# Two-layer transformer on one core: minima passes spread over whole attention groups, causal corners selected on GpSimd, banks of the first passes reassigned, new order at the head and the second projections

**Trace summary.** The page is one execution under the profiler, slowest core; times in us unless marked ns, Lnnn a source line. Parts: engine busy times, 40 slices in busy tenths (PEclk is TensorE's granted clock), DMA queues, the critical chain, the costliest instruction groups (busy, mean ns, idle before and its releaser), DMA issues. The chain is left out here.

```text
span 759.2 us, 11865 instructions
## 1 busy us (share of the span) xinstructions
PE 702.5 (93%) x4438; PEld 516.1 (68%) x4438; DVE 583.7 (77%) x1086; ACT 381.5 (50%) x795; POOL 189.1 (25%) x202
## 2 busy tenths in 40 slices
PE   5999999899999899999999789998987889999997
PEld 2788878788888788787788668786744443434335
DVE  7578998889998789988899995556566867767603
ACT  1465554465553555553655534426431346665673
POOL 8003411343211234113221115607044600000000
PEclk7899999999999999999999999999999999999999
DMA  5010010100010100000000007102989000000001
GB/s 211 28 33 1 1 36 2 47 13 1 2 35 1 60 1 1 1 1 1 1 1 1 0 1 193 30 1 83 206 188 188 3 3 2 2 2 2 2 1 56
DMA packets 14105, 27.38 MB, mean 36 GB/s; under 512 B 1832, under 2 KB 6952, under 8 KB 13920
## 3 DMA queue, kind: packets, MB, share of 16 engines
q1 hardware_dynamic: 13616, 24.25, 12.3%
q0 software_dynamic: 432, 2.36, 1.5%
HBM read 24.66 MB, written 4.21 MB: 38 GB/s over the span
## 5 line engine op out<-in xcount | busy, mean ns | idle before, releaser
L862 ACT ACTIVATE pth<-ps 128x512 fp32r<-128x512 f32 x144 | 82.8, 597 | 89.3 <-PE ps L1458 68.5
L848 ACT ACTIVATE prob<-ps,nmin 128x128 f32<-128x128 f32 (+7 forms) x128 | 94.0, 742 | 47.8 <-DVE nmin L1096 47.3
L1232 DVE TENSOR_REDUCE low<-ps 128x1 f32<-128x512 f32 (+3 forms) x192 | 94.4, 548 | 25.4 <-PE ps L1345 25.1
L970 ACT ACTIVATE pt<-ps 128x512 f32<-128x512 f32 (+3 forms) x192 | 85.6, 495 | 54.7 <-PE ps L1345 53.8
L1055 DVE SCALAR_TENSOR_TENSOR w<-hit,lut_sb,w 128x576 f32<-128x576 bf16 x128 | 110.0, 859 | 1.5
L1107 DVE TENSOR_TENSOR ptl<-ps,pth 128x512 fp32r<-128x512 f32 x144 | 95.6, 681 | 15.2 <-ACT pth L862 15.0
L691 POOL CAST oh<-on 128x512 fp32r<-128x512 f32 x32 | 27.3, 854 | 321.1 <-DVE on L1116 321.1
L1096 DVE TENSOR_REDUCE nmin<-ps 128x1 f32<-128x640 f32 (+6 forms) x88 | 88.7, 1018 | 10.2 <-PE ps L1345 9.9
L1458 PE MATMUL ps<-ident,prob 128*128 128x128 f32 x576 | 81.7, 274 | 2.6 <-DVE ptl L1107 2.3
L1458 PEld LDWEIGHTS ps<-ident,prob 128*128 128x128 f32 x576 | 66.2, 140 | 14.3 <-DVE ptl L1107 6.9
L1345 PE MATMUL ps<-pth,vh 128*128 128x512 f32 x144 | 64.2, 446 | 3.9 <-DVE ptl L1107 2.4
(11 more groups left out here) (222 smaller groups left out, 1572.5 us busy)
## 6 DMA issues: line engine op xcount, KB each, us to landing
qs<-scratch SPq DMA_DIRECT2D x24, 128.0 KB, 8.8
ks<-scratch SPq DMA_DIRECT2D x24, 128.0 KB, 9.5
wq_st<-wqk SPq DMA_DIRECT2D x4, 640.0 KB, 4.0
idx_st<-idx SPq DMA_DIRECT2D x4, 576.0 KB, 4.4
wo_st<-wo SPq DMA_DIRECT2D x4, 512.0 KB, 3.3
share<-shares SPq DMA_DIRECT2D x4, 512.0 KB, 7.5
acc<-x SPq DMA_DIRECT2D x2, 512.0 KB, 4.5
w_st<-w SPq DMA_DIRECT2D x1, 1024.0 KB, 6.0
```

The costliest lines, as they stand in the source:

```text
L848: ins = act.activation(probabilities(i, h), unit_scores(i, h0)[:, k, :, :], ACT.Exp, scale=-1.0, bias=nmin[:, i % 2, h:h + 1], accum_out=s ...
L862: act.activation(pth[:, b % PT_RING, :], src, ACT.Copy).then_inc(tr_h, 1)
L970: act.activation(pt1[:, n % PT1_RING, 0:q1 - q0], ps[:, n % AHEAD, 0:q1 - q0], ACT.Exp, scale=-1.0).then_inc(b_e, 1)
L1232: dve.tensor_reduce(dst, ps[:, bank:bank + -(-width // BANK), :].rearrange("p b n -> p (b n)")[:, 0:width], AX_X, ALU.min).then_inc(a_min, 1)
```

**Old kernel.**

| what | value |
|---|---|
| median of 3 runs (lowest, highest) | 764.5 us (761.51, 765.0) |
| the profiled execution, its time and its span | 761.09 us, 759.2 us |
| busy share of the span: PE, DVE, ACT, POOL | 93%, 77%, 50%, 25% |
| granted TensorE clock, 0 to 20 us and 20 to 40 us | 0.78 and 0.88 |
| TensorE waits for the minima (DVE low), 553 to 610 us | 8.9 us in 5 waits, longest 2.7 |
| TensorE waits for the bf16 input (ACT xb), 495 to 553 us | 3.1 us in 1 wait |
| corner selection on GpSimd, 128x128 bf16 or f32 | 292 ns |

**Task.**

```python
q, k, v = split_heads(x @ w_q), split_heads(x @ w_k), split_heads(x @ w_v)
scores = einsum('bhqd,bhkd->bhqk', q, k) * scale
scores = where(tril(ones), scores, -inf)
attn = einsum('bhqk,bhkd->bhqd', softmax(scores), v)
...
xb = flat.astype(bfloat16)                 # mixture of 8 experts, top 2
he = sigmoid(xb @ wg) * (xb @ wu)          # every expert, width 176
routed = (comb[:, :, None] * (he @ wd)).sum(axis=1)
return x + attn @ w_o + shared_out + routed
```

**Change tried.**

- Second attention: the first passes of groups 1 to 3 no longer end at unit 34 of the group before; they run without a gap over the units 0 to 37, 38 to 84 and 85 to 132 of all 192 units, weighted by width. The turn that moves a group's minima into rows stands 4 units after its last pass (units 42, 89 and 137; before, 37 of each group). The group's own scores are issued 3 units before its first unit (at 45, 93 and 141).
- Its causal corners: the mask matmul of the second scores (128 of them) goes, with the tile `maskt`. GpSimd sets the corner of the exponentials to zero instead, one instruction for the 4 heads of a quad, and the 8 diagonal quads of a group are weighed 2 units later than before.
- First passes of group 0: they begin with the first expert tile and not the fifth, have three places after each down-projection pair of the first half and not two, and their banks are assigned one by one from what is open at each place, with waits for the banks that are taken instead of for all passes.
- Second projections: other banks, and the middle and last parts, the second transposes and the input's second half in another order.
- Head: 18 matmuls and 6 more behind the first transposes (14 before), the second transposes after two projections (one before), and GpSimd splits the first weights only once the first half of the normalised input is there.

```diff
+        LATE = 2
         OT_AFTER = (HALF_DONE[0] + 1) * HG + 3
 
+        def is_diagonal(j, c):
+
+            return j * P >= c * BANK
+
+        DIAGONALS = [n for n, (j, c) in enumerate(QUADS) if is_diagonal(j, c)]
+        WEIGH_AT = [n * HG + HG - 1 + (LATE if n in DIAGONALS else 0) for n in range(NQ)]
+
+        def weighs_at(g, u):
+
+            before = [(g - 1, n) for n in range(NQ) if g > 0 and WEIGH_AT[n] == NU + u]
+            return before + [(g, n) for n in range(NQ) if WEIGH_AT[n] == u]
...
-        PASS_END, ROWS_AT, O_AT = 34, 37, 5
-
-        def pass_beside(u):
-
-            width = [key_chunks(n // HG)[c][1] for n, c in PASS]
-
-            def done(k):
-                return sum(sum(width[:m + 1]) * PASS_END <= k * sum(width) for m in range(len(PASS)))
-            return PASS[done(u):done(u + 1)]
+        PASS_ENDS, ROWS_LATE, O_AT = (0, 38, 85, 133), 5, 5
+        FIXED_COST = 120
+
+        def pass_units():
+
+            unit = [FIXED_COST + query_cols(*QUADS[u // HG])[1] - query_cols(*QUADS[u // HG])[0] for u in range(NU)] * G1
+            entry = [FIXED_COST + key_chunks(n // HG)[c][1] for n, c in PASS]
+            at = {}
+            for g in range(1, G1):
+                u, end = PASS_ENDS[g - 1], PASS_ENDS[g]
+                for k in range(len(PASS)):
+                    while sum(entry[:k + 1]) * sum(unit[PASS_ENDS[g - 1]:end]) > sum(entry) * sum(unit[PASS_ENDS[g - 1]:u + 1]):
+                        u += 1
+                    at.setdefault(u, []).append(("P", g, *PASS[k]))
+            return at
+
+        PASS_AT = pass_units()
 
         def turns_beside(g, u):
 
-            t = []
-            if g < G1 - 1:
-                t += [("P", g + 1, n, c) for n, c in pass_beside(u)]
-                t += [("R", g + 1)] if u == ROWS_AT else []
+            t = list(PASS_AT.get(g * NU + u, []))
+            t += [("R", r) for r in range(1, G1) if PASS_ENDS[r] - 1 + ROWS_LATE == g * NU + u]
...
-        STACK_LATE = 4
         PLACES = [p for half in range(HALVES) for p in [("H", half, it) for it in range(XT)]
                   + [("D", half, pair) for pair in range(2 * half, 2 * half + 2)]]
-        ROOM = {p: (p[0] == "H" and p[1:] >= (0, STACK_LATE)) + 2 * (p[:2] == ("D", 0)) for p in PLACES}
+        ROOM = {p: 1 if p[0] == "H" else 3 if p[:2] == ("D", 0) else 0 for p in PLACES}
...
+        OPEN_AT = 2
+
+        def open_banks(p):
+
+            if p[0] == "D":
+                return (0, 1, 2, 3, 4, 5) if p[2] % 2 == 0 else (2, 3, 4, 5)
+            if p[2] < OPEN_AT:
+                return (5, 6, 7) if p[1] == 0 else (4, 5)
+            return (4, 5, 6, 7) if p[2] < XT - OPEN_AT else (4, 5)
+
+        def first_banks():
+
+            last, banks = [-1] * 8, []
+            for k in range(len(PASS)):
+                bank = min(open_banks(PLACE_OF[k]), key=lambda b: last[b])
+                last[bank] = k
+                banks.append(bank)
+            return banks
+
+        FIRST_BANKS = first_banks()
...
-        WARM = 14
+        WARM = (18, 6)
+        SECOND_AT = 2
...
+        BANKS1 = (4, 5, 6, 7, 0, 1, 4, 5, 2, 3, 6, 7)
+        BANK1_USER = {}
+        for c_, b_ in enumerate(BANKS1):
+            same = [m for m in range(c_) if BANKS1[m] == b_]
+            if same and CHUNKS1[same[-1]] in QK1:
+                BANK1_USER[c_] = QK1.index(CHUNKS1[same[-1]]) + 1
 
         def chunk1_bank(c):
-            return (4 + c) % 8
+            return BANKS1[c]
+
+        MIDDLE_AFTER = {2 * KT - 1: (0, 1), 2 * KT: (2,), 2 * KT + 1: (3,)}
+        for c_ in range(2 * KT + 1, 2 * KT * HALVES):
+            MIDDLE_AFTER[CHUNKS1.index(QK1[c_])] = (c_ - 1,)
+        MIDDLE_AFTER[CHUNKS1.index(V1[VCHUNKS // 2])] = (2 * KT * HALVES - 1,)
...
+            pool.wait_ge(s_xn, TT // 2)
             for piece in range(QK_PIECES):
                 split_qk(0, piece)
+            pool.wait_ge(s_xn, TT)
             split_wv(0)
...
-            for g in range(2, G1):
-                group_values(g)
+            def keep_causal(g, quad):
+
+                first = g * NU + quad * HG
+                pool.wait_ge(b_e, first + HG)
+                slots = pt1[:, first % PT1_RING:first % PT1_RING + HG, 0:P]
+                pool.affine_select(out=slots, in_=slots, compare_op=ALU.is_ge, fill=0.0, base=0,
+                                   pattern=[[0, HG], [1, P]], channel_multiplier=-1).then_inc(b_m, 1)
+
+            for g in range(G1):
+                for k, quad in enumerate(DIAGONALS):
+                    keep_causal(g, quad)
+                    if k == 1 and PAIR <= g + 1 < G1:
+                        group_values(g + 1)
...
-                if c > 0 and CHUNKS1[c - 1] in QK1:
-
-                    middle_part(QK1.index(CHUNKS1[c - 1]))
+                if c == 2 * KT - 1:
+                    large_input(1, 1)
+                for k in MIDDLE_AFTER.get(c, ()):
+                    middle_part(k)
+                if c == 2 * KT:
+                    rounded_input(1)
...
-                if c >= 1:
+                if c == 1:
+                    transposed(1, 1)
+                if c % (2 * KT) > 0:
                     last_part(c - 1)
-            last_part(2 * KT * HALVES - 1)
+                if c % (2 * KT) == 2 * KT - 1:
+                    last_part(c)
...
+            keep_clock(WARM[0])
             transpose_input(0, 0)
+            keep_clock(WARM[1])
...
-                if c == 1:
+                if c == SECOND_AT:
...
+                if c in BANK1_USER:
+                    pe.wait_ge(p1_diff, BANK1_USER[c])
+                elif c > 2 * KT and BANKS1[c] in XT_BANKS[1][KT:]:
                     pe.wait_ge(s_xb, 2 * KT)
-                if c >= 8:
-                    pe.wait_ge(p1_diff, c - 7)
...
-                    if half > 0 and it == 0:
-                        pe.wait_ge(a_min, first_done(("H", 0), ("D", 0)))
-                        pe.wait_ge(x_add, 2 * half)
+                    if it < 2 and held(("H", half, it), 2 * (n % 2), 2 * (n % 2) + 1):
+                        pe.wait_ge(a_min, held(("H", half, it), 2 * (n % 2), 2 * (n % 2) + 1))
+                    if it == OPEN_AT:
+                        pe.wait_ge(*((s_combt, 1) if half == 0 else (x_add, 2 * half)))
...
-                pe.wait_ge(a_min, first_done(*[("H", b) for b in range(half + 1)], *[("D", b) for b in range(half)]))
                 for pair in range(2 * half, 2 * half + 2):
                     if pair >= 2:
                         pe.wait_ge(x_add, pair - 1)
+                    if held(("D", half, pair), 6 + pair % 2):
+                        pe.wait_ge(a_min, held(("D", half, pair), 6 + pair % 2))
...
-                diagonal = q0 == j * P
-                ins = mm(ps[:, n % AHEAD, 0:q1 - q0], ks[:, g * HG + h, j * P:(j + 1) * P],
-                         qs[:, g * HG + h, q0:q1], True, not diagonal)
-                if diagonal:
-                    ins = mm(ps[:, n % AHEAD, 0:P], identb[:], maskt[:], False, True)
-                ins.then_inc(b_s, 1)
+                mm(ps[:, n % AHEAD, 0:q1 - q0], ks[:, g * HG + h, j * P:(j + 1) * P],
+                   qs[:, g * HG + h, q0:q1], True, True).then_inc(b_s, 1)
...
+                if quad in DIAGONALS:
+                    pe.wait_ge(b_m, g * len(DIAGONALS) + DIAGONALS.index(quad) + 1)
...
-                    if u % HG == HG - 1:
-                        weigh(g, u // HG)
-
+                    for group_, quad in weighs_at(g, u):
+                        weigh(group_, quad)
+            for group_, quad in weighs_at(G1, 0) + weighs_at(G1, 1):
+                weigh(group_, quad)
```

More of the change, by code:

```diff
@@ L220, in two_layers @@
         maskb = keep.tile("maskb", [P, P], BF16)
-        maskt = keep.tile("maskt", [P, P], BF16)
         stats = keep.tile("stats", [P, TT, 6], F32)
@@ L374, in two_layers @@
         b_s, b_e, b_v, b_o, b_att = (sem("b_" + n) for n in ("s", "e", "v", "o", "att"))
+        b_m = sem("b_m")
         s_vz, s_vg, s_ones = sem("s_vz"), sem("s_vg"), sem("s_ones")
@@ L496, in two_layers, with held @@
         PLACE_OF = {k: p for p, entries in BESIDE.items() for k in entries}
+        OPEN_AT = 2
[13 more added lines that the diff above has]
+        FIRST_BANKS = first_banks()
         def first_bank(k):
-            return 4 + k % 4 if PLACE_OF[k][0] == "H" else k % 4
-        def first_done(*phases):
-            return sum(len(BESIDE[p]) for p in PLACES if p[:2] in phases)
+            return FIRST_BANKS[k]
+        def held(place, *banks):
+            return max([0] + [k + 1 for k in range(len(PASS)) if PLACES.index(PLACE_OF[k]) < PLACES.index(place)
+                              and FIRST_BANKS[k] in banks])
         def held_before(k):
-            same = [m for m in range(k) if PLACE_OF[m][:2] == PLACE_OF[k][:2] and first_bank(m) == first_bank(k)]
-            return max(same) + 1 if same else 0
+            return max([0] + [m + 1 for m in range(k) if FIRST_BANKS[m] == FIRST_BANKS[k]])
         O1_BANK = 4
```

(37 more changed lines are left out.)

**Forecast.** With passes spread, VectorE's 76 us plus 17 to 20 us of hand-overs was taken to bound the second attention's part with passes. 764.5 - 9 - 3 - 2 - 2 makes 748.5, discounted for interplay to 750 us, range 741 to 761.

**After the run.** The kernel now needs 2.8% less time.

The changed kernel takes 741.53 us (median of 4 runs, 740.21 to 742.41) against 763.45 us (median of 4, 761.51 to 765.0): ratio 0.9721, 95% interval 0.9693 to 0.9749. That is 21.9 us less; 750 us had been forecast.

The account below looks back on a forecast made before the run.

Parts of the forecast that it names:

- three of its four terms: Savings outside the second attention: 3 us beside the experts, 2 us second projections, 2 us head.
- the fourth, the largest: Second attention, part with first passes: spreading them over whole groups turns 103 us into about 94, -9 us.
- The head: forecast 2 us: Start of the kernel, clock 0.78 and 0.88: more warm matmuls and a filled gap bring 2 us.
- Beside the experts: forecast 3 us: TensorE waited 8.9 us for minima there; earlier passes and banks freed singly should bring 3 us.
- Second projections: forecast 2 us: Second projections waited 3.1 us for the bf16 input; the change brings 2 us.
- two small terms behind the passes that cancel: Last 32 us of second attention: masks removed bring 1 to 2 us, late weighing gives about 1 us back.
- 17 to 20 us of hand-overs: Second attention, part with passes: time lost in hand-overs on top of VectorE's 76 us, making about 94 us.
- The hand-over of the rows: Between row turn and first score, 4 units instead of 8: TensorE may stand some 2 us at three group changes.
- 1 us at the end: End of the second attention: late weighing behind a selection gives about 1 us back.
- most of them hide: 128 mask matmuls, 7.7 us of TensorE: most falls under VectorE and ScalarE bounds, already in the -9.
- The way to the other side: GpSimd's selection stalls TensorE 0.5 us at 32 diagonal quads, row hand-overs 2.5 us at three: about 768 us; slower: 0.07.
- the 6 us of hand-overs: Second attention: TensorE standing some 2 us at each of three group changes, already counted within the 94 us.

**Why the forecast of a gain held and most of its terms did not.**

The forecast was 750 us with a range of 741 to 761; measured were 741.5 us, at the range's lower end. Sign and range held, but three of its four terms were too small and the fourth, the largest, was twice what came. That the total came near is in part luck: the three smaller terms, 7 us together, came as 18 us in the traces, and the largest, 9 us, as 4.

**The main cause.** The 22 us come from four places, and the largest is the head, where TensorE stood still and then ran at the lower level of its clock. The traces give 7.6 us for the head, 4.8 us for the second projections, 5.6 us for the first passes beside the experts and 4.0 us for the second attention, the head and the stretch beside the experts read from executions of the new code with no stray fall of the clock and no late DMA there; they are rough to a us or two, as they rest on one trace of the kernel before. Undone one at a time in the changed kernel, the order at the head (the place of the second transposes and GpSimd's two waits) costs 8.2 us (749.7 us), the first passes beside the experts 7.5 us (749.0 us), the second projections 5.6 us (747.2 us) and the two parts of the second attention together 4.2 us (745.7 us). That adds up to 25.5 us against 21.9 us measured; read against the kernel before of the same batch, which took up to 1.9 us more than beside the changed kernel, the parts are 6.8, 7.3, 5.1 and 2.6 us, 21.8 in all. Each has a few us of scatter. The last is not clear of it (ratio to the kernel before 0.9705 to 0.9804, the changed kernel 0.9693 to 0.9749); there the traces show the 4 us.

**The head: forecast 2 us, 8.2 us when undone.** This step failed most, and in its reason too. It said that more warm matmuls and a filled gap would bring 2 us. What was not in the sum at all is GpSimd: it now splits the first query and key weights only behind the first half of the normalised input, and the value and output weights behind the whole. With only these two waits taken out again the kernel took 749.6 us. The trace of one such execution places 3.8 us at the head: the splits held up VectorE's small operations (1.22 us instead of 0.16 us, ending with GpSimd's own operation), so the second transposes came at 19.4 us instead of 16.1 us and the projection behind them 3.8 us later. Those 3.8 us are what is shown for the waits; of the other 4 us of the median 2.9 us lay in that execution beside the experts, in code that was the same, and whether the clock at the head fell in its other executions is open. The Trainium skill, page "SBUF — State Buffer", section "SBUF: two separate sides", describes one pair of ports that VectorE and GpSimd take from each other for a whole instruction; by that rule an operation of VectorE with two SBUF inputs waits out a GpSimd operation that reads SBUF, and the traces agree: the operation of 1.22 us has two inputs and ended within 0.02 us of GpSimd's. The clock is the second part: before the change it was 0.50 from about 11.2 us to 24.8 us, and matmuls of 512 columns stood 0.43 us apart instead of 0.235 us. The 14 of them that ran at that level lost 2.7 us, and eight transposes took 2.30 us instead of 1.23 us: 3.8 us in all. Fourteen filler matmuls, which only keep TensorE busy, instead of 18 and 6 cost 4.0 us in the medians (745.5 us), of which the trace shows 1.3 us at the head, with the clock at 0.65 from 14 to 18 us. With 18 and 6 fillers but the old order of the head the clock still fell, to 0.52 from 18 to 22 us, behind a wait of 3.4 us, and the feed-forward began at 449.5 us instead of 442.0 to 442.3 us; fillers alone do not hold it.

**Beside the experts: forecast 3 us, 7.5 us when undone.** The mechanism was right: TensorE's waits for minima went from 8.9 us to 2.8 us, and to 9.1 us with the old passes. The term was mis-sized: of the 8.9 us of waits 6.1 us went, twice what it took. By the traces the stretch went from 57.8 us to 53.8 us, and to 52.0 to 52.3 us in four executions in which the read of the experts' shares was issued 1.5 us behind their write, as in the kernel before; the one with 53.8 us had 3.5 us there. So 5.6 us is the better figure. With the old passes put back it took 60.7 us, of which up to 3 us go to a mean clock of 0.95. Where the shares came 2.5 to 4.6 us late the stretch took 53.8 to 57.9 us with the same passes, with the clock down to 0.91 of it; why the shares came late there is open.

**Second projections: forecast 2 us, 4.8 us by the traces and 5.6 us when undone.** The forecast took part of one wait of 3.1 us for the bf16 input. That wait went whole, and so did a fall of the clock behind it (0.61 over 520 to 524 us before the change, 0.57 over 512 to 516 us with the old order put back).

**Second attention: forecast 9 us (with two small terms behind the passes that cancel), 4.0 us by the traces and 4.2 us when undone.** The forecast took VectorE's 76 us as the bound, plus 17 to 20 us of hand-overs, and let 103 us become 94. By the traces the part with passes went from 102.2 us to 96.1 us, with VectorE busy 77.0 us of it. The 19.1 us beyond that are inside the 17 to 20, but VectorE as the bound is not borne out. It had not been nearly full while passes ran (before the change 24.4 to 25.6 us of the 29 to 30.5 us of each group's passes), and after the change the chain of work that ended last goes through its minima for 14.8% of this part (22.0% before) and through TensorE's matmuls for 69.1%. TensorE's work alone is not the bound either, as 7.7 us of masks put back cost next to nothing; what sets the 96 us was not found. The part without passes, which was to stay as it was, grew from 33.0 us to 35.2 us, with the last group's rows now waited for in it and the clock at 0.79 for 8 us behind that wait. The clock fell there in all seven traces with this hand-over, and in none of the four in which the rows had more time.

Three more things were weighed. The hand-over of the rows, forecast as 2 us at three places, is there: 4.7 us of DMA waits. But it is not what limits the gain: ending the passes 4 units earlier removed those waits, and the waits for minima rose from 2.1 us to 4.5 us instead (744.7 us, no faster). Second, ScalarE's output copies wait 10.6 us where they waited 1.3 us, a cost that the forecast had only as 1 us at the end. They wait 7.0 us with the old spread put back, 4.7 us with the masks back and the quads weighed at once, and 1.3 us with both, so the late weighing and the spread share it; whether these waits cost time was not tried. Third, the masks: 128 of them at 0.06 us are 7.7 us of TensorE's stream, and the forecast said that most of them hide. They do: put back alone they cost 1.4 us (743.0 us), inside the noise.

In the medians the two parts of the second attention do not add up. The spread put back alone cost 9.0 us (750.5 us), more than spread and masks together (4.2 us). About half of that is the clock: over the second attention it was 0.95 with the spread alone put back and 1.00 with both. Taken off as an upper bound, the spread costs 4.4 us of the stretch, the masks 0.5 us and both 4.1 us, and the one run with the spread put back that had the changed kernel's mean clock of 0.995 took 746.6 us, 5.1 us more. So 4 to 5 us is the spread's worth; why the clock fell with the one and not with the other was not tried.

**The way to the other side** that had been named, a stall of 0.5 us at each of 32 diagonal quads, did not come: the selection takes 0.63 us and TensorE waited for it once, 1.1 us, at the very end. (The time named for it, 768 us, is not the 750 with its 16 and 8 us added, which make 774; it holds only with the 6 us of hand-overs taken off that the forecast already had.)

**The clock over the whole kernel.** The mean granted clock rose from 0.982 (median of seven runs of the kernel before) to 0.995. As an upper bound, 0.013 of 760 us is about 10 us of the 22, and it lies inside the stretches above and not beside them; no term of the forecast but that of the head had the clock in it.

**What to carry to other kernels.**

Look at what a helper engine does in the stretch before the busiest engine starts: holding back work that nobody needs yet (weights split on GpSimd) brought here about as much (3.8 us at the head) as the rearranged main loop (4 us). Price a removed wait of TensorE with the clock that falls behind it, which the granted clock in narrow stretches shows. Undo the parts of a change together as well as alone: 9.0 us and 1.4 us alone were 4.2 us together. And compare stretches of several traces, with the clock in each: one execution can carry a fall of the clock or a late DMA that the change did not make.

**What the runs showed of the hardware.**

- A VectorE operation on 128x4 elements took 1.21 us beside a GpSimd operation of 1.27 us and ended with it (0.16 us otherwise); four normalising operations of 128x256 took 2.5 us together beside GpSimd and 1.4 us without it in the first half, 3.3 us beside GpSimd and 1.9 us with one short GpSimd operation beside them in the second.
- A selection (`affine_select`) on GpSimd takes 292 ns for 128x128 and 634 ns for 128x512 fp32: four times the elements, 2.2 times the time.
- Differences between runs of one kernel mostly go with TensorE's clock: 760.7 us at a mean of 0.986, 768.2 us at 0.977. The 7.5 us are close to 0.009 of the time (6.9 us).
- Three small DMAs of rows from one SBUF tile into another need 3.2 us from the first issue to the matmul that uses them (695.16 to 698.39 us).
